# Where the products with the values stand within an attention step

## The edit

In TensorE's program, the two calls of `weigh_values` are moved from behind the score burst to the end of the step, behind the transposes and the dense unit. The other engines' programs, the buffers and the semaphores are as before.

```diff
--- before.py
+++ after.py
@@ -1364,10 +1364,6 @@
                         scores_t(b, g, i)
                         if entry or step + LEAD < STEPS:
                             scores(*ahead(b, step))
-                    if i == 0 and (leave if g == 0 else attend):
-                        weigh_values(*((b - 1, 3, 3) if g == 0 else (b, g - 1, 3)))
-                    if attend and i in (2, 4, 6):
-                        weigh_values(b, g, i // 2 - 1)
                     if i == NEGATE and attend and (entry or g < 3):
                         max_transpose(*((b, g + 1) if g < 3 else (b + 1, 0)))
                     if i == 1 and (leave if g == 0 else attend):
@@ -1397,6 +1393,10 @@
                             project_qk(b + 1, QK.index(step))
                         if step in V:
                             project_v(b + 1, V.index(step))
+                    if i == 0 and (leave if g == 0 else attend):
+                        weigh_values(*((b - 1, 3, 3) if g == 0 else (b, g - 1, 3)))
+                    if attend and i in (2, 4, 6):
+                        weigh_values(b, g, i // 2 - 1)
 
             last_use["T"] = last_use[0] = last_use[1] = (params_in, 0)
             project_v(0, 0)
```

## What the kernel has to compute

```python
x = x + a_alpha * _attention(_ada_rmsnorm(x, t, attn_gamma_w, attn_beta_w), W_q, W_k, W_v, W_o)
return x + f_alpha * _swiglu(_ada_rmsnorm(x, t, ffn_gamma_w, ffn_beta_w), gate_w, hidden_w, out_w, out_b)
...
q = split(x @ W_q.T)
k = split(x @ W_k.T)
v = split(x @ W_v.T)
attn = jax.nn.softmax(scale * jnp.einsum('bnqd,bnkd->bnqk', q, k), axis=-1)
o = jnp.einsum('bnqk,bnkd->bnqd', attn, v)
```

## Where the time went without the edit

| | |
|---|---|
| median of 3 runs | 1189.38 us (1186.82 to 1191.55) |
| the profiled execution's own time | 1189.05 us |
| its span in the trace | 1187.3 us |
| TensorE busy | 1078.1 us, 91% of the span |
| VectorE busy | 711.1 us, 60% |
| ScalarE busy | 646.3 us, 54% |
| GpSimd busy | 364.9 us, 31% |
| values products (line 1286) | 1024 matmuls, 139.0 us busy |
| mean granted TensorE clock | 0.948 |

### One profiled run, no edit

The page is one execution under the profiler, slowest core; times in us unless marked ns, Lnnn a source line. Parts: engine busy times, 40 slices in busy tenths (PEclk is TensorE's granted clock), DMA queues, the critical chain, the costliest instruction groups (busy, mean ns, idle before and its releaser), DMA issues.

```text
span 1187.3 us, 18662 instructions
## 1 busy us (share of the span) xinstructions
PE 1078.1 (91%) x6950; PEld 729.7 (61%) x6950; DVE 711.1 (60%) x1060; ACT 646.3 (54%) x1003; POOL 364.9 (31%) x299
## 2 busy tenths in 40 slices
PE   5626999999985798999999999999999999989978
PEld 2114888888874242566666666666656656656768
DVE  1145666666665767665666666665676766665242
ACT  1223677777773256555655664665664565555432
POOL 0024445666541000222322332232241233123233
PEclk9656999999997599999999999999999999999989
DMA  9971111110003223121131131122122112100000
GB/s 356 379 209 58 54 55 54 54 42 31 18 1 109 78 91 84 57 75 44 45 110 37 37 116 46 37 93 70 28 81 69 50 63 72 55 19 2 10 10 18
DMA packets 48905, 86.50 MB, mean 73 GB/s; under 512 B 9008, under 2 KB 21168, under 8 KB 46576
## 3 DMA queue, kind: packets, MB, share of 16 engines
q1 hardware_dynamic: 45616, 82.43, 21.3%
q10 hardware_dynamic: 3200, 2.88, 0.9%
HBM read 61.95 MB, written 23.07 MB: 72 GB/s over the span
## 4 chain that ended last, share of the span: by engine, by line
PE 60%; DVE 3%; ACT 2%; issue 2%; POOL 1%; SPq 0%; DMA 0%; POOLq 0%; ACTq 0%; DVEq 0%
PE bank L75 12%; PE bank L1286 10%; PE bank L76 10%; PE bank L77 10%; PE score_pair L1274 9%; PE score_pair L1255 5%; DVE maxes L1608 2%; PE bank L1294 1%; PE bank L1212 1%; ACT probs L1477 1%; PE bank L1323 1%; PE bank L1303 1%; DVE act_t_lo L1639 1%; PE bank L1263 1%; ACT act_t_hi L1495 0%
## 5 line engine op out<-in xcount | busy, mean ns | idle before, releaser
L1608 DVE TENSOR_REDUCE maxes<-score_pair 128x2 f32<-128x1024 f32 x256 | 312.8, 1225 | 215.7 <-PE score_pair L1255 214.7
L1477 ACT ACTIVATE probs<-score_pair 128x1024 f32<-128x1024 f32 x256 | 261.8, 1023 | 219.7 <-PE score_pair L1274 219.4
L1760 POOL TENSOR_TENSOR hid_lo<-full_c,hid_hi 128x512 fp32r<-128x512 f32 x64 | 83.2, 1300 | 265.5 <-ACT hid_hi L1507 265.5
L75 PE MATMUL bank<-act_t_hi,wt_hi 128*128 128x256 f32 (+1 forms) x520 | 159.9, 308 | 1.4 <-DVE act_t_hi L1585 1.4
L76 PE MATMUL bank<-act_t_lo,wt_hi 128*128 128x256 f32 (+1 forms) x520 | 147.4, 283 | 0.0
L77 PE MATMUL bank<-act_t_hi,wt_lo 128*128 128x256 f32 (+1 forms) x520 | 146.9, 282 | 0.0
L1274 PE MATMUL score_pair<-stack_q,stack_k 49*128 49x512 f32 x512 | 130.8, 506 | 13.7 <-ACT probs L1477 11.1
L1286 PE MATMUL bank<-probs,v 128*32 128x512 f32 x1024 | 139.0, 615 | 0.1
L75 PEld LDWEIGHTS bank<-act_t_hi,wt_hi 128*128 128x128 f32 x520 | 98.8, 190 | 60.2 <-issue 57.1
L1255 PE MATMUL score_pair<-stack_k,stack_q 48*128 48x512 f32 x512 | 111.8, 430 | 8.5 <-DVE maxes L1608 4.6
L75 PE MATMUL score_pair<-up_hi,h_hi 128*128 128x512 f32 x256 | 106.6, 416 | 6.1 <-POOL h_lo L903 6.1
(11 more groups left out here) (175 smaller groups left out, 1974.8 us busy)
## 6 DMA issues: line engine op xcount, KB each, us to landing
qk_scratch<-split SPq DMA_DIRECT2D x28, 512.0 KB, 2.7
stack_q<-qk_scratch SPq DMA_DIRECT2D x192, 64.0 KB, 2.1
stack_k<-qk_scratch SPq DMA_DIRECT2D x192, 64.0 KB, 2.1
xres<-wdd_t SPq DMA_DIRECT2D x8, 1024.0 KB, 9.8
xres<-wdu_t SPq DMA_DIRECT2D x8, 1024.0 KB, 11.4
xt<-x_t SPq DMA_DIRECT2D x8, 512.0 KB, 3.9
xres<-x SPq DMA_DIRECT2D x8, 512.0 KB, 4.9
xt<-pieces SPq DMA_DIRECT2D x8, 512.0 KB, 3.3
```

Source lines behind the costliest of these rows:

```text
L75: pe.matmul(out, left[0], right[0], start=start, stop=False)
L1477: act.activation(probs[:, t % 2, 2 * jj:2 * jj + 2, :], ST[:, :, :], ACT.Exp, scale=DH ** -0.5).then_inc(exp_ready, 1)
L1608: dve.tensor_reduce(out[:, :, 4 * jj + t], banks[i % len(banks)][:, :, :], axis=AX.X, op=ALU.max).then_inc(max_ready, 1)
L1760: pool.tensor_tensor(out, value, hi, ALU.subtract)\
```

## A guess before measuring

The prediction took TensorE to bound the attention part from the second sequence on. No cost for the order, +4 us and 1 us for waits on the copy and -3 us at step 4 gave +2 us on 1189.4: 1191 us, between 1181 and 1202.

## Timing with the edit

The kernel now needs 0.59% more time.

The changed kernel takes 1196.62 us (median of 6 runs, 1193.82 to 1199.14) against 1189.13 us before (6 runs, 1186.82 to 1191.55): a ratio of 1.0059, 95% interval 1.0045 to 1.0074. It is slower by 7.5 us. The profiled execution took 1199.14 us, with a span of 1197.3 us.

A forecast was written before the change was run, and what follows sets the result against it.

The forecast's parts named there:

- the order itself costs nothing: In even steps, products trading places with the dense unit on TensorE: the sum of a step was expected not to move.
- the 0.1 us either way: Price of dense work followed by products, which no row shows, over about 106 steps; the bulk of the range.
- the head transposes would wait for the copy: Head transposes wait 0.08 us and a hand-off, estimated 0.15 us, in about 28 groups: +4 us.
- The last round: In the last round, with no scores to hide behind, the wait for the copy costs another 1 us.
- the products would fill the wait at step 4: At step 4 products behind the output transposes fill 1.00 us of the wait for their remainder: -3 us.
- The step that failed: Pricing of the late copy of a group's result: only head transposes wait, 0.15 us in about 28 groups, +4 us.
- the predicted +2 us: Sum of the predicted terms for the whole kernel, on top of 1189.4 us.
- No change, within 0.5%: Case that the whole kernel's time stays within 0.5% of before; chance 0.53.
- the case that had been given 0.28: Case that the whole kernel gets slower by over 0.5%; chance 0.28.
- the strongest way to a faster kernel: TensorE enters products more cheaply from dense work than from scores, 0.1 us in 106 steps: 11 us back, about 1180 us.

## Looking back

### Why the prediction was right about the range and wrong about where the time goes

The main cause of the measured 7.5 us is one place, the products of step 8. (The kernel works through a body of 32 steps, numbered from 0, for each sequence, and in the first seven bodies it also projects the queries and keys of the next sequence.) Moved alone they made the kernel slower by 0.84% (1199.05 us against 1189.08 us); with all others moved and these left in place it took 1187.71 us, no different from before. Behind their dense unit, the work of another sequence, they end 1.6 us later in the step; ScalarE's copy of the heads waits for them, and behind the copy in the same queue stands the rounding of the projection of step 7, which frees a bank that the projection of step 9 needs. That step grew from 2.66 to 3.67 us in seven bodies, 7.1 us. With only the rounding put ahead of the copy in ScalarE's program, and TensorE's order left as changed, step 9 fell back to 2.78 us and the kernel took 1192.20 us; with the mean squares of that step put ahead too, bodies 2 to 5 took 94.52 us each, as before the change, and the kernel took 1191.73 us.

- **That the order itself costs nothing** on TensorE was right. Even steps without transposes took 3.25 to 3.28 us before and 3.26 to 3.28 us after (step 10 aside, with 3.32 us), with products between scores and dense work or between dense work and scores; the 0.1 us either way that the range was built on did not come.
- **That the head transposes would wait for the copy** of the heads was right in kind and about right in size. Estimated were 0.15 us in 28 groups, 4 us; measured were 0.10 to 0.12 us in steps 1, 17 and 25, and 0.12 us of step 9's growth is what stays when the rounding is put ahead, together about 3.2 us. The last round lost 0.8 us, by the time from the last step's scores to the start of the last matmul (61.93 to 62.74 us), where 1 us was said; over the four profiles with that place late it lost 0.7 to 1.4 us.
- **That the products would fill the wait at step 4** was right: step 5 fell by 0.46 us, 3.2 us in seven bodies where 3 us was said, and with that place moved alone the kernel took 1186.34 us against 1189.08 us.
- **The step that failed** is the one that priced the late copy by what TensorE itself reads of it. The sum looked at the head transposes alone and left out what else stands behind the copy in ScalarE's program. At steps 16 and 24 nothing urgent does: the steps behind them grew by no more than the 0.12 us of the head transposes. At step 8 it is the rounding, and behind that the mean squares, the next exponential and the second rounding. The missing term is 0.89 us in step 9, by the run with the rounding ahead, times seven bodies, 6.2 us. Another 1.1 us stand in steps 10 and 11 of bodies 1 to 6 (0.07 to 0.10 us in step 10 of each, 0.19 and 0.50 us in step 11 of two). With both the predicted +2 us becomes +9 us, and with the other terms at their measured sizes (+3.2, +0.8 and -3.2 us) it is +8.1 us, against the 7.5 us measured; the difference lies mainly in the first two bodies.
- **The predicted 1191 us with its range of 1181 to 1202 us** held 1196.62 us, but its width stood for another uncertainty than the one that made the difference, so that it held was in part luck. No change, within 0.5%, was called the likeliest case; the measured 0.59% lies just beyond it, in the case that had been given 0.28. What was named as the strongest way to a faster kernel, a cheaper switch from dense work into the products, did not happen at all.

### What to carry to other kernels

When work on the bottleneck engine is moved later inside a step, follow its first reader on the other engine and then read that engine's program downwards from there: everything behind the reader moves late too, whether or not it depends on the moved work. Price what each of those instructions releases, above all those that free a bank or a buffer for the bottleneck engine two units further on. And where a change repeats over many places, look at them one by one: here one place gave 3 us, one lost 7 us, and most of the rest gave nothing.

### What the runs showed of the hardware

- A switch between the score pairs, four products of 32 output partitions and the dense matmuls costs the same in every order that was tried: products followed by dense work or by scores took 0.99 to 1.00 us from start to start, and a score burst 0.67 us ahead of either.
- TensorE's busy time rose from 1078.1 to 1085.1 us with the same 6950 matmuls, so here a busy share is blind to a loss of this kind. With all places but step 8 moved it was 1082.9 us, and that kernel lost nothing. The largest new entry in TensorE's waits, 4.1 us from 450 us on, is also less than what the steps show: the one of step 9 in body 3 is listed with 0.65 us, and the matmul that waits started 0.90 us later behind the head transposes than before.
- The granted clock was lower for short stretches at the same two places in the profiles of the two kernels with the late copy at step 8 and nothing put ahead of it: 0.86 from 430 to 480 us and 0.97 from 1040 to 1090 us, against 0.93 to 0.97 and 1.00 in the five others. Around the end of the first body, three stretches of 5 us from 465 us on had 0.56, 0.50 and 0.57 in the changed kernel, and 1.00, 0.76 and 0.55 in the kernel before. In the last attending body of the changed kernel it was 1.00 up to 1072 us and 0.50, the lower of the clock's two levels (1.2 GHz), from 1074 to 1076 us. TensorE had just waited 0.97 and 1.16 us for exponentials. In the kernel before it waited 0.97 and 1.14 us in the same steps, and the clock stayed at 1.00, so these waits alone did not bring it down. Products at the lower clock took up to twice as long, as in the run with step 8 alone late, whose row of the timeline reads:

```profile
1073.90 1.93 PE L1286 MATMUL bank<-probs,v 128*32 128x512 f32 x8
```

At a granted clock of 1.00 four products show 1.06 us. One profile of each kernel does not say whether the late copy brings the clock down there or whether it was chance.
